# Two chunks contracted together in 64-column halves, in a recommender's interaction kernel

**Profile.** The page is one execution under the profiler, slowest core; times in us unless marked ns, Lnnn a source line. Parts: engine busy times, 40 slices in busy tenths (PEclk is TensorE's granted clock), DMA queues, the critical chain, the costliest instruction groups (busy, mean ns, idle before and its releaser), DMA issues.

```text
span 208.7 us, 11145 instructions
## 1 busy us (share of the span) xinstructions
PE 179.7 (86%) x4998; PEld 151.6 (73%) x4998; DVE 129.6 (62%) x444; ACT 118.4 (57%) x327; POOL 133.9 (64%) x150
## 2 busy tenths in 40 slices
PE   1899999968876887697999899789999597999885
PEld 1555554658775777696999888778999486888774
DVE  4612999989984869669209494783659593801300
ACT  2246878889173748556149475682759473335412
POOL 5777897977777777777777777777777773000000
PEclk9999999997999999999999999999999999999999
DMA  5998000001110111110111110111010110000000
GB/s 129 293 235 214 13 0 13 6 15 18 16 17 16 16 22 16 16 19 16 17 20 19 16 19 16 18 20 16 16 19 18 19 17 16 3 3 3 3 3 0
DMA packets 12499, 7.14 MB, mean 34 GB/s; under 512 B 3346, under 2 KB 12178, under 8 KB 12452
## 3 DMA queue, kind: packets, MB, share of 16 engines
q1 hardware_dynamic: 8356, 4.33, 8.9%
q0 software_dynamic: 4096, 2.11, 6.6%
HBM read 6.43 MB, written 0.00 MB: 31 GB/s over the span
## 4 chain that ended last, share of the span: by engine, by line
PE 62%; POOL 16%; issue 12%; ACT 4%; DVE 3%; DMA 1%; DVEq 0%
PE psum L612 60%; POOL rows L279 16%; PE psum L660 2%; ACT blocks L488 1%; DMA rows<-in_rows,idx 1%; DVE left_space L432 1%; ACT w_sb L503 1%; ACT near_first L508 1%; DVE blocks L289 0%; DVE stems L401 0%; DVE left_space L437 0%; ACT left_space L525 0%; ACT v_square L494 0%; ACT pairs L481 0%; DVE start_row L287 0%
## 5 line engine op out<-in xcount | busy, mean ns | idle before, releaser
L279 POOL DMA_INDIRECT rows<-in_rows,idx x128 | 132.7, 1037 | 40.1 <-issue 38.7
L612 PE MATMUL psum<-blocks,pairs 64*64 64x64 f32 (+1 forms) x2048 | 38.8, 225 | 10.5 <-issue 10.5
L612 PEld LDWEIGHTS psum<-blocks,pairs 64*64 64x64 f32 x2048 | 36.1, 140 | 11.8 <-issue 11.8
L432 DVE COPY left_space<-psum 32x128 f32<-32x128 f32 x64 | 18.2, 284 | 33.8 <-PE psum L612 33.1
L432 DVE COPY w_sb<-psum 32x128 f32<-32x128 f32 x64 | 18.2, 284 | 17.3 <-PE psum L612 16.5
L488 ACT COPY blocks<-stems 32x256 f32<-32x256 f32 x64 | 25.5, 399 | 0.6
L503 ACT COPY w_sb<-psum 32x128 f32<-32x128 f32 x64 | 16.4, 257 | 16.7 <-PE psum L612 16.0
L503 ACT COPY left_space<-psum 32x128 f32<-32x128 f32 x64 | 16.4, 257 | 16.3 <-PE psum L612 15.6
L612 PE MATMUL psum<-w_rest,w_sb 128*128 128x400 f32 x64 | 23.5, 532 | 1.0 <-DVE w_rest L306 1.0
L413 DVE TENSOR_TENSOR pairs<-psum,stems 128x224 f32<-128x224 f32 (+6 forms) x112 | 23.9, 283 | 0.5
L612 PEld LDWEIGHTS psum<-w_rest,w_sb 128*128 128x128 f32 x64 | 12.9, 203 | 11.5 <-issue 2.5
(11 more groups left out here) (80 smaller groups left out, 227.1 us busy)
## 6 DMA issues: line engine op xcount, KB each, us to landing
w_sb<-in_L_rec_W SPq DMA_DIRECT2D x4, 512.0 KB, 6.7
rows<-in_rows,idx POOLq DMA_INDIRECT x128, 2.4
top<-in_W_top SPq DMA_DIRECT2D x2, 512.0 KB
w_space<-in_L_rec_W SPq DMA_DIRECT2D x2, 256.0 KB, 3.8
w_sb<-in_L_rec_W SPq DMA_DIRECT2D x4, 128.0 KB, 6.2
ids_sb<-in_ids SPq DMA_DIRECT2D x1, 64.0 KB, 1.9
dense<-in_dense_ctx SPq DMA_DIRECT2D x1, 32.0 KB, 3.9
top_ctx<-in_W_top SPq DMA_DIRECT2D x1, 32.0 KB
```

The costliest lines, as they stand in the source:

```text
L279: pool.indirect_dma_start(rows[:, c % CT, j * D:(j + 1) * D], None, table, bass.IndirectOffsetOnAxis(idx[:, g:g + 1], 0)).then_inc(gathere ...
L432: last = nc.vector.tensor_copy(fields[k * F:(k + 1) * F], wide_bank[side * SIDE:side * SIDE + F, k])
L612: return nc.tensor.matmul(*args, **kw)
```

**Starting point.**

| what | us |
|---|---|
| time, median of 3 runs (lowest, highest) | 211.87 (211.47, 213.57) |
| time of the profiled execution | 210.5 |
| its span in the profile | 208.7 |
| TensorE busy with matmuls | 179.7 (86%) |
| VectorE, ScalarE, GpSimd busy | 129.6, 118.4, 133.9 |
| chain that ended last: TensorE, GpSimd, "issue", ScalarE, VectorE | 62%, 16%, 12%, 4%, 3% of the span |
| one chunk formed on TensorE, from the timeline (107.67 to 110.28) | 2.61 |
| one copy of squares by ScalarE, 32 x 128 (eight a chunk) | 0.257 |
| one transpose of rows by VectorE (two a chunk) | 0.434 |

**Computes.**

```python
e = jnp.stack([tbl_f[ids[:, f]] for f in range(32)], axis=1)       # 512 x 32 x 32
x = e; res = []
for W in (W0, W1):                    # W0: 32*32 x 128, W1: 32*128 x 128
    z = einsum('bhd,bmd->bhmd', e, x).reshape(b, 32 * x.shape[1], 32)
    x = einsum('bpd,pj->bjd', z, W)
    res.append(x)
z = sum(concatenate(res, axis=1), axis=-1)                         # 512 x 256
h = relu(concatenate([z, dense_ctx], axis=1) @ W_top1 + b_top1)    # 272 -> 512
h = relu(h @ W_top2 + b_top2)                                      # 512 -> 256
y = h @ W_top3                                                     # 256 -> 1
```

**Modification.** Two neighbouring chunks share one buffer and are contracted together: 64 matmuls with 64 columns of left side, in turn into two groups of 64 PSUM partitions, with fold2 to add the two groups. This happens for chunks 0 to 13; chunks 14 and 15 are contracted singly as before. A pair's contraction stands right behind the forming of its second chunk (sums_in_turn), except for the first two pairs, behind chunks 3 and 4. Three towers stand whole behind the forming of chunks 6, 8 and 12 (tower_in_turn), the last at the end as before. VectorE saves a chunk's sums right after it has formed that chunk's products, the far sums first; ScalarE saves the near sums first and the squares after them, then forms the next chunk's blocks, and only then copies parts and takes its steps of the tower. The contraction's terms go in the order far, near, fields, squares, each with its own wait.

```diff
-KEPT = 2 * CT
+X2 = 2 * X
+NP = NC // 2
+KEPT = CT
...
+        fold2 = sbuf("fold2", [P, X2])
...
+        def couples(flat, start, rows):
+            return [flat[:, start + n * rows * X2:start + (n + 1) * rows * X2].rearrange("p (h x) -> p h x", x=X2)
+                    for n in range(KEPT // 2)]
+        near_t = couples(near_first, 0, F) + couples(left_space, 0, F)
+        far_t = couples(w0_space, 0, HALF) + couples(left_space, F * P, HALF)
         at = (F + HALF) * P
-        field_t = chunks(w1_flat, 0, F4) + chunks(left_space, at, F4)
-        square_t = chunks(w1_flat, F4 * P, SQUARED) + chunks(left_space, at + F4 * P, SQUARED)
+        field_t = couples(w1_flat, 0, F4) + couples(left_space, at, F4)
+        square_t = couples(w1_flat, F4 * P, SQUARED) + couples(left_space, at + F4 * P, SQUARED)
+        def chunk_of(sums, c):
+            return sums[c // 2 % KEPT][:, :, c % 2 * X:(c % 2 + 1) * X]
...
+        EARLY = 3
+        def sums_in_turn(c):
+            if c < 2 * EARLY - 1:
+                return c - EARLY, c - EARLY + 1
+            if c < NC - 2:
+                return c // 2, c // 2 + c % 2
+            return c - NC + 2 + NP - 1, c - NC + 2 + NP
+        def tower_in_turn(c):
+            return {6: 0, 8: 1, 12: 2}.get(c)
...
             def save_far(c):
-                if c >= KEPT:
-                    dve.wait_ge(parts_summed, c - KEPT + 1)
+                if c // 2 >= KEPT:
+                    dve.wait_ge(parts_summed, c // 2 - KEPT + 1)
                 dve.wait_ge(far_formed, c + 1)
+                far = chunk_of(far_t, c).rearrange("p h (r x) -> p h r x", r=2)
+                if c >= EARLY:
+                    nc.vector.tensor_copy(far, far_bank).then_inc(far_saved, 1)
                 for side in range(QPC):
-                    fields = side_of(field_t[c % KEPT], side)
+                    fields = side_of(chunk_of(field_t, c), side)
                     for k in range(F // F4):
                         last = nc.vector.tensor_copy(fields[k * F:(k + 1) * F],
                                                      wide_bank[side * SIDE:side * SIDE + F, k])
                 last.then_inc(fields_saved, 1)
-                dve.wait_ge(squares_saved, c + 1)
-                nc.vector.tensor_copy(far_t[c % KEPT].rearrange("p h (r x) -> p h r x", r=2), far_bank
-                                      ).then_inc(far_saved, 1)
+                if c < EARLY:
+                    dve.wait_ge(squares_saved, c + 1)
+                    nc.vector.tensor_copy(far, far_bank).then_inc(far_saved, 1)
...
             save_far(1)
             for k in range(NN):
                 add_moved(k)
-            for c in range(3, NC):
-                save_far(c - 1)
+            save_far(EARLY - 1)
+            for c in range(EARLY, NC):
                 turn_rows(c)
                 form_products(c)
-            save_far(NC - 1)
+                save_far(c)
...
             def save_near(c):
-                if c >= KEPT:
-                    act.wait_ge(parts_summed, c - KEPT + 1)
-                act.wait_ge(far_formed, c + 1)
+                if c // 2 >= KEPT:
+                    act.wait_ge(parts_summed, c // 2 - KEPT + 1)
+                if c < EARLY:
+                    act.wait_ge(far_formed, c + 1)
+                    save_squares(c)
+                act.wait_ge(near_formed, c + 1)
+                near = chunk_of(near_t, c)
+                for r in range(2):
+                    nc.scalar.copy(near[:, :, r * X // 2:(r + 1) * X // 2], near_bank[r]).then_inc(near_saved, 1)
+                if c >= EARLY:
+                    act.wait_ge(far_saved, c + 1)
+                    save_squares(c)
+            def save_squares(c):
                 for side in range(QPC):
-                    squares = side_of(square_t[c % KEPT], side)
+                    squares = side_of(chunk_of(square_t, c), side)
                     for k in range(F // F4):
                         last = nc.scalar.copy(squares[k * F:(k + 1) * F],
                                               wide_bank[side * SIDE + F:(side + 1) * SIDE, k])
                 last.then_inc(squares_saved, 1)
-                act.wait_ge(near_formed, c + 1)
-                for r in range(2):
-                    nc.scalar.copy(near_t[c % KEPT][:, :, r * X // 2:(r + 1) * X // 2], near_bank[r]
-                                   ).then_inc(near_saved, 1)
-            def save_parts(c):
-                act.wait_ge(parts_summed, c + 1)
-                if c:
-                    act.wait_ge(x_summed, c)
+            def save_parts(n):
+                act.wait_ge(parts_summed, n + 1)
+                if n:
+                    act.wait_ge(x_summed, n)
                 nc.scalar.copy(parts, ps_parts).then_inc(parts_saved, 1)
             def save_x(t):
-                act.wait_ge(x_summed, (t + 1) * CT)
+                act.wait_ge(x_summed, (t + 1) * 2 if t < T - 1 else NP + 1)
...
-            for c in range(CT - 1, NC):
-                k = c - 3 if c < KEPT else c - 2
-                t, step = divmod(c - KEPT + 1, CT)
-                save_near(c - 1)
-                if c in (KEPT - 1, NC - 1):
-                    if c == KEPT - 1:
-                        save_x(t)
-                    save_parts(k)
-                    tower_step(0, t)
-                    if c == NC - 1:
-                        tower_step(1, t)
-                    k += 1
-                for _ in form_blocks(c):
-                    pass
-                if c > KEPT and k % CT == 0:
-                    save_x(k // CT - 1)
-                save_parts(k)
-                if KEPT - 1 < c < NC - 1 and step < 3:
-                    tower_step(step, t)
-            save_near(NC - 1)
-            tower_step(2, T - 2)
-            save_parts(NC - 1)
+            save_near(EARLY - 1)
+            for _ in form_blocks(EARLY):
+                pass
+            for c in range(EARLY, NC):
+                save_near(c)
+                if c < NC - 1:
+                    for _ in form_blocks(c + 1):
+                        pass
+                first, last = sums_in_turn(c)
+                for n in range(first, last):
+                    save_parts(n)
+                t = tower_in_turn(c)
+                if t is not None:
+                    save_x(t)
+                    for step in range(3):
+                        tower_step(step, t)
             save_x(T - 1)
...
-            def sum_chunk(c):
-                kept = c % KEPT
-                if c:
-                    pe.wait_ge(parts_saved, c)
+            def sum_chunks(n):
+                if n:
+                    pe.wait_ge(parts_saved, n)
+                if n < NP - 1:
+                    c, width, own = 2 * n + 1, X2, slice(0, X2)
+                else:
+                    c, width = NC - 2 + n - (NP - 1), X
+                    own = slice(c % 2 * X, (c % 2 + 1) * X)
+                kept = c // 2 % KEPT
+                def sum_terms(k, sums, weights, at):
+                    for f in range(weights.shape[1]):
+                        part = (at + f) * width % P
+                        last = mm(ps_parts[part:part + width, k, :], sums[kept][:, f, own], weights[:, f, :],
+                                  start=(at + f) * width < P, stop=True, skip_group_check=True)
+                    return last
                 pe.wait_ge(far_saved, c + 1)
+                sum_terms(1, far_t, v_far, 0)
                 pe.wait_ge(near_saved, (c + 1) * 2)
+                sum_terms(1, near_t, v_near, HALF)
                 pe.wait_ge(fields_saved, c + 1)
+                sum_terms(0, field_t, w0_sb, HALF + F)
                 pe.wait_ge(squares_saved, c + 1)
-                terms = [(1, far_t[kept][:, h, :], v_far[:, h, :]) for h in range(HALF)]
-                terms += [(0, field_t[kept][:, f, :], w0_sb[:, f, :]) for f in range(F4)]
-                terms += [(1, square_t[kept][:, f, :], v_square[:, f, :]) for f in range(SQUARED)]
-                terms += [(1, near_t[kept][:, h, :], v_near[:, h, :]) for h in range(F)]
-                for n, (k, sums, v) in enumerate(terms):
-                    part = slice(n % Q * X, (n % Q + 1) * X)
-                    last = mm(ps_parts[part, k, :], sums, v, start=n < Q, stop=True, skip_group_check=True)
-                last.then_inc(parts_summed, 1)
-            def add_parts(c):
-                t, i = c // CT, c % CT
-                pe.wait_ge(parts_saved, c + 1)
-                if c == 0:
+                sum_terms(1, square_t, v_square, HALF + F + F4).then_inc(parts_summed, 1)
+            def add_parts(n):
+                pe.wait_ge(parts_saved, n + 1)
+                if n < NP - 1:
+                    t, own, adds = n // 2, slice(n % 2 * X2, (n % 2 + 1) * X2), fold2
+                else:
+                    c = NC - 2 + n - (NP - 1)
+                    t, own, adds = T - 1, slice(c % CT * X, (c % CT + 1) * X), fold
+                if n == 0:
```

(46 more changed lines are left out.)

**Effect.** Slower: a run takes 8.5% more time than it did.

| | before | after |
|---|---|---|
| median, us (lowest, highest; executions) | 212.72 (211.47, 217.9; 4) | 233.37 (229.21, 239.28; 4) |
| time of the profiled execution, its span, us | 210.5, 208.7 | 229.2, 227.4 |
| TensorE busy with matmuls, us | 179.7 | 183.0 |
| mean granted TensorE clock (1 is 2.4 GHz) | 0.992 | 0.91 |

The change makes the kernel slower: ratio 1.085, 95% interval 1.066 to 1.104.

A forecast was written before the change was run, and what follows sets the result against it. TensorE was taken to set the pace, in step with a loop between engines: 65.1 + 130.5 us of rounds to 195.6, an 18.4 us tail, span about 214, time some 1.8 above; predicted 216 us, range 207 to 222.

The forecast's parts named there:

- The step that failed: Rounds of chunks 3 to 14: 72.8 + 40.5 + 17.2 = 130.5 us, so the last chunk is formed at 195.6 us.
- The three rounds with a whole tower: Rounds where a tower stands behind ScalarE's blocks, with two 2.05 us layers and exposed activations: about 13.5 us each.
- the four block copies: ScalarE's blocks of the next chunk, ahead of a whole tower: at least 4 x 0.4 us.
- The seven rounds with a pair's contraction: Rounds with a pair's sum on TensorE: 2.6 + 7 + 0.6 and some issue gaps, 10.4 us each.
- The other two: Remaining rounds of chunks 3 to 14: 8.6 us each, 17.2 us together.
- A pair's contraction: On TensorE, two tiles of 64 columns side by side instead of four of 32: about 7 us a pair.
- The loop through VectorE: Forming, saving, turning and multiplying the next chunk, forming it: 8.6 us form to form, 5.6 us of it VectorE's.
- The tail behind the last chunk's forming: Work after the last chunk is formed: stays about 18.4 us, making the span about 214 us.
- The other side: Rounds follow the gather without backlog, last chunk formed near 183 us, kernel about 203 us; faster by over 1%: chance 0.20.

**Why the prediction was right in its direction and wrong in its size.**

The forecast was slower by 2%, 216 us with a range up to 222. The change cost 8.5%, and the median was 233.4 us.

**The main cause.** The change leaves TensorE waiting in long pieces, and two costs of like size follow. The first is the wait for a whole tower, whose input stands at the end of ScalarE's queue of near sums, squares and next blocks. With the tower's steps spread over three rounds, and nothing else altered, the span fell from 227.4 to 217.1 us. The second is the clock: behind waits of 4.2 to 4.9 us TensorE ran at 1.2 GHz. With matmuls nobody reads (filler) put into the five longest waits, and the order unaltered, the span fell to 216.4 us, with the clock full over the whole stretch from chunk 3 to chunk 15. With both (filler in the waits that the spread tower leaves), the kernel took 208.3 us, 0.974 of the time before.

**The step that failed.** The forecast summed the rounds of chunks 3 to 14, the stretch between the forming of chunk 3 and that of chunk 15, to 130.5 us, and priced each from rows taken at 2.4 GHz: the fall of the clock behind a wait was put at nothing. Measured were 145.7 us. Of the 15.2 us that were missing:

- The clock: 10.1 us. With the waits filled, so that the clock stayed at 1.00, the same order took 135.55 us. The forecast saw the idle time coming and took it for idle time only. Before, TensorE idled 14.6 us in this stretch too, in waits of at most 1.7 us each and without losing its clock; so the rows that the forecast was worked out from held no price for a long wait. What the low clock costs did stand in the trace before, ahead of the stretch: forming chunk 1 took 4.05 us at a clock of 0.58, where a chunk takes 2.6 at full clock.
- The three rounds with a whole tower: 3.8 us. They were put at 13.5 us each and took 14.7, 14.6 and 15.1 at full clock (16.2, 16.5 and 17.9 as changed). Of what stands ahead of the copy of x, the tower's input, on ScalarE the forecast named only the four block copies, "at least 4 x 0.4 us"; ahead of these stand two copies of near sums (1.07 us) and eight of squares (2.14 us) as well. It does not say how its 13.5 us are made up, so which part of them fell short is not shown.
- The seven rounds with a pair's contraction: 1.6 us. They were put at 10.4 us and took 10.6 on average at full clock.
- The other two, at 8.6 us each, came out 0.3 us shorter in all at full clock (8.50 and 8.35 us).

These sum to 10.1 + 3.8 + 1.6 - 0.3 = 15.2 us. In the kernel with filler and the order unaltered, two of the five waits are covered wholly, so the filler may itself hold up TensorE a little there, and the clock's share may be slightly larger than 10.1 us.

**What held.** A pair's contraction took 7.14 us, as forecast (7 us, with half as many matmuls, two side by side instead of four); two single ones had taken 7.26. The Trainium skill, "TensorEngine Tiling (Array Packing)", section "When to Use Tiling", gives twofold packing for 64 columns and fourfold for 32; the measured times agree. The loop through VectorE, 8.6 us from form to form, showed as 8.77 and 8.35 us in the two rounds with neither pair nor tower (the second holds the single contraction of chunk 14). The tail behind the last chunk's forming, put at 18.4 us, took 16.0, which hid 2.4 us of the miss.

**The other side.** The way to 203 us was that the rounds follow the gather once no backlog stands ahead of the last chunk. The backlog did go, but the waits that took its place formed chunk 15 at 211.4 us, later than the 190.3 before. With tower spread and waits filled it was formed at 189.1.

What stays open: fillers were put in different places in the two kernels that had them, and each span is one execution's, so the two costs, about 10 us each, are not known to a microsecond. That an order of real work without filler would do as well as 208.3 us was not tried.

**What to carry to other kernels.**

Look at how long each wait is, and not only at their sum: in the stretch from chunk 3 to chunk 15, 14.6 us of idle in pieces of at most 1.7 us left TensorE at 2.4 GHz, and 26.4 us with pieces of 4 to 5 us cost 10 us more through the clock. Short waits are no guarantee, as the clock of 0.58 behind waits of 0.92 and 0.80 us in the kernel before shows. Work that fills the gaps of a loop between engines (here single steps of the tower) is worth keeping spread: that alone took the span from 227.4 to 217.1 us. For the sums no run shows it; paired, with the tower spread and the waits filled, the kernel was faster than before. And a small copy that another engine waits for belongs ahead of bulk work in its engine's queue: moving one copy of 0.37 us to the front of its round, three times, took the kernel from 1.085 to 1.050 of the time before.

**What the runs showed of the hardware.**

- The clock fell where TensorE had waited 4.71 us, and the 16 records behind took 3.78 us instead of 2.05; behind 4.21 us of waiting, two layers in a row took 3.78 us each, with 0.69 us between them. Waits of some 3 us went either way: with x copied first in its round, the 16 records took 3.08 us behind 3.10 us of waiting, and 2.05 and 2.48 behind two waits of 3.23. The Trainium skill, "TensorE: Matmul & The Clock Gate", section "What's actually happening", gives two states of 1.2 and 2.4 GHz, of which the low one is the default that activity lifts; the stretches at 0.50 and 1.00 agree.
- Useless matmuls made the kernel faster: 20.7 us of them took 11 us off the span, and 14.8 us of them (3 x 4.15 + 2.32) 10.3 us in the kernel with the tower spread.
